# One perceiver kernel: linear and local stage in one block, first projection moved among the last linear batches, last shift on TensorE, output stored in three parts

**Profile.** The page is one execution under the profiler, slowest core; times in us unless marked ns, Lnnn a source line. Parts: engine busy times, 40 slices in busy tenths (PEclk is TensorE's granted clock), DMA queues, the critical chain, the costliest instruction groups (busy, mean ns, idle before and its releaser), DMA issues.

```text
span 2272.2 us, 49686 instructions
## 1 busy us (share of the span) xinstructions
PE 2110.1 (93%) x16354; PEld 1711.6 (75%) x16354; DVE 1704.8 (75%) x4834; ACT 1338.1 (59%) x3908; POOL 494.2 (22%) x274
## 2 busy tenths in 40 slices
PE   3899999999997757899999999999999999999986
PEld 3677877877875435788888888888888888888875
DVE  5777676676673557889888978897889788988872
ACT  1667466566563015567666766676667666766661
POOL 2111011011100012323222322232223222322210
PEclk9999999999998878899999999999999999999998
DMA  3000000000000400011111111111111111111000
GB/s 113 6 11 1 6 11 1 6 11 1 19 12 12 137 0 11 13 45 36 32 50 50 31 33 50 50 31 33 50 48 33 33 50 46 36 31 50 13 13 21
DMA packets 47107, 70.12 MB, mean 31 GB/s; under 512 B 9078, under 2 KB 33828, under 8 KB 46628
## 3 DMA queue, kind: packets, MB, share of 16 engines
q1 hardware_dynamic: 44516, 62.34, 9.0%
q10 hardware_dynamic: 2368, 4.98, 0.6%
HBM read 50.54 MB, written 1.05 MB: 23 GB/s over the span
## 4 chain that ended last, share of the span: by engine, by line
PE 55%; issue 2%; ACT 2%; DVE 1%; DMA 1%; POOL 0%; SPq 0%; DVEq 0%; ACTq 0%; POOLq 0%
PE ps_loc L1559 17%; PE ps_loc L1665 10%; PE ps_loc L1636 7%; PE ps_loc L1675 5%; PE ps_loc L1598 4%; PE ps_loc L1609 4%; PE ps_loc L1625 4%; PE ps_loc L1578 3%; DMA late<-y_all 1%; ACT prob_loc L1806 0%; PE ps_loc L1647 0%; DMA w_raw<-in_ffn_Wqkv_dram 0%; PE ps_loc L1542 0%; ACT L1838 0%; POOL rnorm L2289 0%
## 5 line engine op out<-in xcount | busy, mean ns | idle before, releaser
L2289 POOL TENSOR_TENSOR rnorm<-norm_floor,half_loc 128x32 f32<-128x32 f32 x48 | 302.4, 6301 | 620.1 <-DVE norm_floor L1979 498.2
L1559 PE MATMUL ps_loc<-w_high,xT 128*128 128x512 f32 x1152 | 379.1, 410 | 5.4 <-DVE w_low L1968 3.8
L1806 ACT ACTIVATE prob_loc<-prob_loc,top_loc 128x128 f32<-128x128 f32 x768 | 298.4, 398 | 39.8 <-DVE top_loc L2043 36.8
L1665 PE MATMUL ps_loc<-xnT_loc,w 128*128 128x256 f32 (+1 forms) x1056 | 252.7, 385 | 2.4 <-DVE kT_loc L2109 1.2
L658 ACT ACTIVATE prob<-prob,new_top 128x256 f32<-128x256 f32 x512 | 252.1, 496 | 0.0
L1559 PEld LDWEIGHTS ps_loc<-w_high,xT 128*128 128x128 f32 x1152 | 204.7, 189 | 55.7 <-issue 11.8
L2043 DVE CUSTOM_DVE_ANT_0 prob_loc<-ps_loc,const,rnorm 128x128 f32<-128x128 f32 x768 | 218.9, 345 | 27.1 <-PE ps_loc L1598 25.4
L840 DVE CUSTOM_DVE_ANT_0 prob<-ps_cross,bias 128x256 f32<-128x256 f32 x512 | 185.0, 420 | 67.3 <-PE ps_cross L440 52.8
L1798 ACT ACTIVATE qT_loc<-ps_loc 128x512 f32<-128x512 f32 x96 | 57.4, 598 | 302.1 <-PE ps_loc L1578 302.1
L1559 PE MATMUL ps_loc<-w_low,xT 128*128 128x512 f32 x576 | 228.4, 397 | 0.0
L1665 PEld LDWEIGHTS ps_loc<-xnT_loc,w 128*128 128x128 f32 (+1 forms) x1056 | 191.4, 190 | 28.9 <-DVE kT_loc L2109 2.4
(11 more groups left out here) (184 smaller groups left out, 4324.8 us busy)
## 6 DMA issues: line engine op xcount, KB each, us to landing
w_raw<-in_ffn_Wqkv_dram SPq DMA_DIRECT2D x24, 512.0 KB, 5.4
v_mid<-v_loc SPq DMA_DIRECT2D x48, 256.0 KB, 3.6
w_raw<-in_ffn_Wqkv_dram SPq DMA_DIRECT2D x24, 256.0 KB, 4.0
wo<-in_ffn_Wo_dram SPq DMA_DIRECT2D x24, 256.0 KB, 3.7
w<-in_ffn_W_dram SPq DMA_DIRECT2D x12, 341.0 KB, 4.0
w<-in_ffn_W_dram SPq DMA_DIRECT2D x6, 640.0 KB, 5.2
ctx_raw<-in_ctx_dram SPq DMA_DIRECT2D x12, 256.0 KB, 2.6
w<-in_ffn_W_dram SPq DMA_DIRECT2D x12, 256.0 KB
```

Source lines behind the costliest of these rows:

```text
L1559: ins = pe.matmul(ps[:, DENSE + j % 2, :], xT[:, px, kk, t * P:(t + 1) * P], wqkv[pw][:, kk, col:col + 512], start=kk == 0 and n == 0, sto ...
L1665: ins = pe.matmul(ps[0:n, DENSE + m % 2, part * T:(part + 1) * T], w1[:, kk, col:col + n], xnT[:, kk, :], start=kk == 0, stop=kk == KD - 1)
L1806: ins = act.activation(pr, pr, ACT.Exp, bias=top[:, h, t:t + 1], scale=-1.0, accum_out=total[:, h, t:t + 1])
L2289: pool.tensor_tensor(rnorm[:, b % 2, t, :], norm2_floor[:, :], half[:, :], ALU.pow).then_inc(rnorm_done, 8)
```

**Starting point.**

| | value |
|---|---|
| median of 3 runs | 2274.18 us (2271.08 to 2274.73) |
| the profiled execution, its own time | 2274.03 us |
| span in the trace | 2272.2 us |
| mean granted TensorE clock | 0.972 |
| TensorE busy | 2110.1 us (93%) |
| VectorE busy | 1704.8 us (75%) |
| ScalarE busy | 1338.1 us (59%) |
| GpSimd busy | 494.2 us (22%) |

**Reference program.**

```python
x = x + cross_attention(x, ctx, mask)
# linear attention, per batch; LN is a layer norm over the 256 columns
n = LN(x)
q = n + n @ Wq + bq
k_s, v_s = n + n @ Wk[s] + bk[s], n + n @ Wv[s] + bv[s]      # s = 0, 1
state = prod_s(k_s^T v_s / 1024)                              # per head of 16, block diagonal
x = x + (LN(q @ state) * ln_g + ln_b) @ Wo + bo
y = LN(x)
# six local layers: 16 heads of 64, window 64
def attn(y):
    q, k, v = y @ Wqkv           # 256 x 3072
    q, k = l2norm(q), l2norm(k)  # then scales and rotation
    return local_attention(q, k, v) @ Wo
for i in range(6):               # shift: right half of the columns moved down by one row
    y = y + attn(shift(y))
    y = y + ffn(shift(y))        # LN, 256 -> 2 x 682, gelu gate, 682 -> 256
out = x + y
```

**Patch.** The linear stage's functions are called from inside the local block, so that the blocks of the linear stage and of the store are gone. The semaphores' starting values are set at the end of the cross attention. The first linear statistics no longer wait for the bias loads. The transposes, the twelve projection products and the rotation of batch 0 of the first layer are issued among the operations of the linear batches 3 and 4. The low part of the first layer's weights is computed by GpSimd, not VectorE. In the last slot the moved copy of the last batch is made by three matmuls against a shifted identity into PSUM; the shifted identity is a slice of the constants that begins one column ahead of the identity, so that every constant lies one column (4 bytes) further on. The sum of x and y for batches 0 to 2 is taken between the gates of the last feed-forward, that of the last batch in two tiles straight from PSUM, and each of the three parts is stored by a DMA of its own. The v tiles of even and odd batches are now two tensors, and several tiles lie elsewhere in SBUF, which is not shown. The diff, cut to its core (the functions of the linear stage are otherwise moved as they were; ScalarE's and the remaining functions of GpSimd are in the new order of calls):

```diff
-C_ID = 0
+C_LATE = 0
+C_ID = C_LATE + 1
...
                 chunks(sp, attended(sp, b, word), load)
             sp.wait_ge(w_split, 2 * KD)
             k.load_linear_weights(sp)
+            begin_at(sp, U, k.lin_counts)
+            begin_at(sp, B * U, k.layer_counts)
+            begin_at(sp, B * U, (k.wqk_in, k.wv_in, k.wo_in, k.w1_in, k.w2_in))
...
+        def moments(src):
+
+            hold(dve, dve_held)
+            for t in range(TT):
+                ins = dve.bn_stats(stats[:, t, :], src(t))
+            ch.link(ins)
+            hold(dve, dve_held)
+            for t in range(TT):
+                ins = dve.bn_aggr(mv[:, t, :], stats[:, t, :])
+            ch.link(ins)
+            dve.tensor_scalar(var[:, :], mv[:, :, 1], EPS, None, ALU.add).then_inc(ln_var, 1)
+
+        def normal(src, dst, n):
+            dve.wait_ge(ln_rstd, n + 1)
+            for t in range(TT):
+                ins = dve.tensor_scalar(dst(t), src(t), mv[:, t, 0:1], rstd[:, t:t + 1], ALU.subtract, ALU.mult)
+            return ins
+
+        def norm_x(u, b, n):
+            moments(lambda t: xt(b, t))
+            dve.wait_ge(xnT_full, u)
+            dve.wait_ge(kv_done, u)
+            normal(lambda t: xt(b, t), lambda t: xn[:, t, :], n).then_inc(xn_ready, U)
...
+            ins.then_inc(q_done, U)
+
+        def keys_values_out(u, s):
+            if s == 0:
+                dve.wait_ge(bias_in, 80)
                 dve.wait_ge(xn_ready, u + U)
                 dve.wait_ge(st_full, u)
...
-            dve.wait_ge(bias_in, 80)
-            first = Chain(dve, dve_step)
...
     LAYER = B * U
...
-        v = sb("v_loc", [P, 2, TT, INNER])
+        v_even = sb("v_even", [P, TT, INNER])
...
-        prob = sb("prob_loc", [P, 2 * RING, TT, P])
...
+        ps = k.banks("ps_loc", ctx)
+        y_out = k.layer_counts[-1]
+        with ExitStack() as shared:
+            linear = linear_parts(k, ps, y_out, lambda name, shape, dt=F32: k.sb(name, shape, dt, shared))
+        linear_sync, linear_tensor, linear_scalar, linear_vector, linear_gpsimd, linear_finished = linear
+        v = (v_even, sb("v_odd", [P, TT, INNER]))
+        prob = sb("prob_loc", [P, 2 * RING, TT, P])
+        pT = sb("pT", [P, 2, 2, TT, P])
+        xn = sb("xn_loc", [P, TT, D])
+        xnT = sb("xnT_loc", [P, KD, T])
         gate = sb("gate", [P, 2, T])
-        ps = k.banks("ps_loc", ctx)
+        k.lin_place.close()
+        qT = k.sb("qT_loc", [P, PAIRS, T], F32, ctx, "right")
+        kT = k.sb("kT_loc", [P, PAIRS, T], F32, ctx, "right")
+        oT, uT = qT, kT
 
         DENSE, WIDE_OUT, FFN_OUT, TURN, OUT = 0, 2, 3, 6, 7
         TURN_QK = (4, 5, 2, 3)
+        FINISHED = [slice(0, (B - 1) * TT)] + [slice(t, t + 1) for t in range((B - 1) * TT, B * TT)]
...
 
             def shift(L, b):
 
                 sp.wait_ge(y_mid, L + U * (b + 1))
                 sp.dma_start(late[1:P, b * TT:(b + 1) * TT, :], k.y[0:P - 1, b * TT:(b + 1) * TT, P:D]).then_inc(late_in[b], 16)
-                sp.dma_start(late[0:1, b * TT + 1, :], k.y[P - 1:P, b * TT, P:D]).then_inc(edge_in[b], 16)
...
-                shift(L, 3)
                 if not last:
+                    shift(L, 3)
                     k.load_layer_weights(sp, i + 1, "wo")
...
+            out = k.io["out"].rearrange("b (t p) c -> p (b t) c", p=P)
+            for n, tiles in enumerate(FINISHED):
+                sp.wait_ge(x_sum, n + 1)
+                sp.dma_start(out[:, tiles, :], k.x[:, tiles, :]).then_inc(out_done, 16)
+            sp.wait_ge(out_done, 16 * len(FINISHED))
...
+                    if before_last and t == 0:
+                        shift_last(a + U)
                 ins.then_inc(f2_full, U)
+
+            def shift_last(a):
+
+                pe.wait_ge(y_mid, a + U)
+                pe.wait_ge(pT_done, a + U)
+                pe.wait_ge(edge_set, 1)
+                for t in range(TT):
+                    parts = [(k.const[:, C_LATE:C_LATE + P], t)] + [(w_raw[:, 0, 0:P], t - 1)] * t
+                    for n, (move, src) in enumerate(parts):
+                        ins = pe.matmul(ps[:, TURN, t * P:(t + 1) * P], move, k.y[:, (B - 1) * TT + src, P:D],
+                                        start=n == 0, stop=n == len(parts) - 1)
+                ins.then_inc(late_full, 1)
+
+            def narrow_last(a):
+
+                pe.wait_ge(u_done, a + U)
+                for t, bank in enumerate((FFN_OUT, WIDE_OUT)):
+                    if t == 0:
+                        pe.wait_ge(y_out, a - U + LAYER + U)
+                    for m in range(FM):
+                        ins = pe.matmul(ps[:, bank, 0:D], uT[:, m, t * P:(t + 1) * P], w2[:, m, :],
+                                        start=m == 0, stop=m == FM - 1)
+                    ins.then_inc(f2_half, 1)
...
-                    narrow(f, fb)
+                    narrow(f, fb, not ahead)
...
+            lin_turn_xn, queries, keys_values, states, lin_out, turn_yn, lin_project_out = linear_tensor(pe)
+            pe.wait_ge(k.lin_wq_in, 16)
+            pe.wait_ge(k.lin_wkv_in, 64)
+            lin_turn_xn(U)
+            queries(U)
+            keys_values(U, 0)
+            keys_values(U, 1)
+            states(U)
+            lin_turn_xn(2 * U)
+            lin_out(U)
+            queries(2 * U)
+            keys_values(2 * U, 0)
+            turn_yn(U)
+            keys_values(2 * U, 1)
+            lin_project_out(U)
+            states(2 * U)
+            lin_turn_xn(3 * U)
+            lin_out(2 * U)
+            queries(3 * U)
             turn_x(LAYER, 0)
+            keys_values(3 * U, 0)
             pe.wait_ge(zeros_set, 3)
-            for j in range(SLOTS):
-                project(LAYER, 0, j)
+            project(LAYER, 0, 0)
+            turn_yn(2 * U)
+            project(LAYER, 0, 1)
+            keys_values(3 * U, 1)
+            lin_project_out(2 * U)
+            project(LAYER, 0, 2)
+            states(3 * U)
+            project(LAYER, 0, 3)
+            lin_turn_xn(4 * U)
+            lin_out(3 * U)
+            project(LAYER, 0, 4)
+            queries(4 * U)
+            keys_values(4 * U, 0)
+            project(LAYER, 0, 5)
+            turn_yn(3 * U)
+            project(LAYER, 0, 6)
+            keys_values(4 * U, 1)
+            lin_project_out(3 * U)
+            states(4 * U)
+            project(LAYER, 0, 7)
+            project(LAYER, 0, 8)
+            lin_out(4 * U)
+            project(LAYER, 0, 9)
+            project(LAYER, 0, 10)
+            turn_yn(4 * U)
+            project(LAYER, 0, 11)
             turn_x(LAYER + U, 1)
+            lin_project_out(4 * U)
+            linear_finished(pe)
             layer(LAYER, True, False)
...
-            narrow(f, B - 1)
+            narrow_last(f)
...
-            x_out(LAYER)
+            lin_xn_out(U)
+            lin_xn_out(2 * U)
             for h in range(4):
                 weights_high(LAYER, h)
-            for j in range(SLOTS):
+            yn_out(U)
+            for h in range(4, 8):
+                weights_high(LAYER, h)
+            lin_xn_out(3 * U)
+            x_out(LAYER)
+            for h in range(8, PIECES):
+                weights_high(LAYER, h)
+            qkv_out(LAYER, 0, 0)
+            yn_out(2 * U)
+            for j in range(1, 4):
                 qkv_out(LAYER, 0, j)
-                for h in (2 * j + 4, 2 * j + 5):
-                    if h < PIECES:
-                        weights_high(LAYER, h)
-                if j in (3, 7):
-                    squares(LAYER, j // 4)
+            lin_xn_out(4 * U)
+            squares(LAYER, 0)
+            for j in range(4, 6):
+                qkv_out(LAYER, 0, j)
+            yn_out(3 * U)
+            for j in range(6, 8):
+                qkv_out(LAYER, 0, j)
+            squares(LAYER, 1)
+            for j in range(8, 11):
+                qkv_out(LAYER, 0, j)
+            yn_out(4 * U)
+            qkv_out(LAYER, 0, 11)
             x_out(LAYER + U)
...
-            def moments(a, b, shifts):
+            def halves(b, t, last):
+
+                return (k.y[:, b * TT + t, 0:P], ps[:, TURN, t * P:(t + 1) * P] if last else late[:, b * TT + t, :])
+
+            def moments(a, b, shifts, last=False):
 
                 dve.wait_ge(y_mid, a + U)
-                dve.wait_ge(late_in[b], shifts)
-                dve.wait_ge(edge_in[b], shifts)
+                if last:
+                    dve.wait_ge(late_full, 1)
+                else:
+                    dve.wait_ge(late_in[b], shifts)
                 for t in range(TT):
-                    for n, part in enumerate(halves(b, t)):
+                    for n, part in enumerate(halves(b, t, last)):
                         ins = dve.bn_stats(stats[:, t, n, :], part)
...
                 add_attention(a, b)
+                if not ahead:
+                    moments(a, b, None, last=True)
...
-            dve.wait_ge(zeros_set, 1)
```

(174 more changed lines are left out.)

379 lines of the change are left out of this document (161 added, 218 removed).

**Outcome.** The kernel now needs 1.6% less time.

| | before | after |
|---|---|---|
| median (lowest to highest) | 2272.63 us of 4 (2269.3 to 2274.73) | 2235.26 us of 4 (2229.51 to 2239.0) |
| the profiled execution, its own time | 2274.03 us | 2229.51 us |
| span in the trace | 2272.2 us | 2227.7 us |
| mean granted TensorE clock | 0.972 | 0.984 |

A forecast was written before the change was run, and what follows sets the result against it. Ahead of the first slot neither TensorE nor VectorE limits alone, with waiting between them; at the end a chain of single steps sets the time. 2274.2 - 33 - 12 gives about 2229 us, range 2217 to 2243.

The forecast's parts named there:

- The main cause, ahead of the first slot: Before the first attention slot: first transposes of q and k at 850 us, not 883.38; 33 us saved together.
- TensorE's unchanged 93 us of busy time: Up to the first transposes: no matmul goes away; 93 us of TensorE work would fit into 117 us, four fifths busy.
- the weight split: Between linear start and first transposes: it moves from VectorE to GpSimd, within the 33 us; no size of its own.
- The bias wait: Start of the linear stage: VectorE stands 8.00 us for bias loads; about 7 us come off the path.
- The end: Chain of single steps at the kernel's end: shift, matmuls, last sum and store together save 12 us.
- the moved copy on TensorE: Last slot: normalization, held by the shift's DMA until 2238.78 us, begins about 5 us sooner with the shift on TensorE.
- The clock's share in the 44 widening matmuls: End: TensorE idles less ahead of the 44 matmuls, which took 12.13 us; about 2.5 us more saved.
- The sum and the store: End: last sum leaves the path but for a quarter-sized step, store carries an eighth of the bytes: 2 and 2.5 us.
- The layers between: The six layers from 883 to 2229 us: they should keep their time.
- The rival named by the forecast: Six layers: tables, identity and tiles lie elsewhere; 4% slower operations would cost 54 us, giving 2283; chance of slower 0.02.

**Why the prediction was right, and where its terms were off.**

The prediction said 2229 us, from 2217 to 2243, faster; measured were 2235 us by the median and 2229.5 in the profiled execution.

**The main cause, ahead of the first slot.** Forecast were 33 us by an earlier start of the linear stage and by filling its last batches with the first projection and rotation; the traces have 35.0 us (first transposes at 848.4 us, forecast 850, before 883.4). With only the order put back, so that the first projection and rotation follow the last linear batch, the transposes came at 867.6 us and the kernel took 2250.3 us against 2232.0 beside it: the interleaving is the main cause, with 19.2 us of the 35.0. Five traces with the changed order need 115.8 to 120.5 us from the first linear statistics to the first transposes, and 135.0 us with the old order, so that by single traces it is 14.5 to 19.2 us. The other 15.8 us, split by marks in the two traces, are 5.5 up to the linear stage's last addition (the start that no longer waits for the bias loads), 6.9 from there to the first projection product (no block boundary, where TensorE had waited 7.5 us, and no wait of 3.0 us for the split weights), and 3.4 from there to the first norms. No run separates the boundary from the split.

**The reason given for it was off in two places that cancelled.** The forecast put TensorE's unchanged 93 us of busy time into 117 us at four fifths busy. TensorE was busy 71% of 116.4 us, less than forecast, and it got by with that as the same matmuls took 82.9 us: filled gaps raised the granted clock over the stretch from 0.80 to 0.90 of 2.4 GHz. So less waiting gave 23.5 us and the clock 10.5, and the forecast knew nothing of the second; that its 850 us came so near is in part luck. The 10.5 us hold the luck of one trace too: in other traces of the same order these matmuls took up to 87.8 us and the stretch was longer by as much. What the forecast took for fixed work isn't: in these traces a matmul's time depends on how idle the engine was before. Timeline of the kernel before, four transposes after 7.5 us without work:

```profile
843.90 1.12 PE L1542 MATMUL ps_loc<-const,y_all 128*128 128x128 f32 x4 [7.54 <-SPq L125]
```

Timeline of the changed kernel, four transposes in a filled place:

```profile
808.71 0.66 PE L1218 MATMUL ps_loc<-const,lin_yn 128*128 128x128 f32 x4 [1.19 <-DVE lin_yn L1270]
```

Four transposes take 1.12 us in the one and 0.66 in the other; the granted clock from 840 to 850 us was 0.50 before (1.2 GHz) and 1.00 from 800 to 810 us after (2.4 GHz). The Trainium skill, "TensorE: Matmul & The Clock Gate", Part 1: The HAM clock gate, says that the array's clock is gated to half when the engine has been idle; these rows agree.

**What the forecast of VectorE missed.** It took the weight split as gone from VectorE. The split's 7.7 us went, but three of eight pairs of normalizations from SBUF ran beside GpSimd's pieces and took 2.50 to 2.62 us each, undisturbed 0.73; the eight pairs together took 11.4 us in place of 5.9. So about 5.6 us, nearly three quarters of the relief, came back. The Trainium skill, "SBUF — State Buffer", Who interferes with whom, states that VectorE, in a mode that takes both of its ports, and GpSimd contend for a shared port pair: the first to issue holds it for the whole instruction, and the other fully blocks. The ends of these operations agree, each 0.15 us behind that of a piece, and normalizations that read PSUM kept their 0.54 us beside the pieces. That the pieces would do less harm elsewhere in GpSimd's order was not tried.

**The bias wait.** That the first linear statistics no longer wait for the bias loads was forecast as about 7 us off the path. The first statistics begin 8.35 us sooner (732.6 for 741.0), of which 5.5 had reached the last linear addition where the old order was kept; with the wait alone put back into the changed kernel the transposes came 6.6 us later. The forecast of this term was right by the traces; the median of the kernel's time with that wait, 2235.5 us, is too scattered to show it.

**The end.** Forecast were 12 us by the moved copy on TensorE and by the split sum and store; the trace has 12.5. By its steps: the matmuls behind the normalization begin 9.6 us after the last attention and not 15.4, so 5.8 us where 5 were forecast. The clock's share in the 44 widening matmuls was forecast as 2.5 us and was 0.7 in the profiled execution (12.13 to 11.41 us) but 2.3 in the second (9.85): that term is luck within these bounds. With the copy given back to the DMAs the end part took 38.3 us, and 36.7 with the constants moved back as well, and not 30.3 or 28.8. The sum and the store were forecast as 4.5 us and gave 6.0: from the end of the last matmul of the kernel to the end of the span it takes 2.6 us, before 8.6. Both parts were larger than was taken: from the last addition's end to the end of the span it is 2.2 us with a store of 128 KB, before 5.5 us with 1 MB, and the last addition on the path takes 0.42 us, not a quarter but less than a fifth of the 2.29.

**The layers between** were to keep their time; they lost 3.0 us. The rival named by the forecast, that operations are slower since tables and tiles lie elsewhere, was right that the place costs time, wrong in how, and far off in size (54 us, where the stretches named next sum to 2.6). With the constants moved back by their one column the stretches that had grown by 0.84 us once and by about 0.35 us in each of five layers were as short as before. No operation of VectorE, ScalarE or GpSimd was slower by it: the DMA that copies the moved half landed after 8.6 us, not 7.8, and VectorE waited for it. With the tile that takes the copy moved on by another 32 bytes it landed after 8.3 us. The last slot's further 1.5 us weren't in a second execution (47.7 us, before 47.3, the profiled one 48.8). The first slot gave 2.2 us back (from its transposes to its added attention 51.6 us, before 53.8), but that is not sure either: with the same code there it took 51.6 us in three traces at a granted clock of 0.96 or 0.97, and 53.9 to 54.3 us in four at 0.83 to 0.91.

**The 6 us between forecast and median** aren't a wrong term of the change. The traced marks sum to 44.5 us, 0.5 less than forecast, and the traced execution was the fastest of its four. The eight executions of the changed kernel on two occasions ran from 2226.8 to 2239.2 us, and the time goes with the mean granted clock, 0.986 for the fastest and 0.979 to 0.980 for the three slowest. In a third kernel with the same code ahead of the first slot that stretch took 4.6 us more, with matmuls 4.9 us longer busy. A time read from one trace leaves this out. In which stretches the executions of 2239 us lose it stays open, for none of them was traced. The four traces with the changed kernel's order and end show where such time can go: 5.1 us in the matmuls ahead of the first slot (82.7 to 87.8), 2.4 in the first slot (51.6 or 54.0), 2.0 in the last one (47.3 to 49.3) and 1.7 in the 44 widening matmuls (9.85 or 11.5).

**What to carry to other kernels.**

Two stages that each leave TensorE waiting for VectorE gain twice when they are interleaved: the gaps close and, as the engine isn't idle as long, its matmuls run at the higher clock; so size the gain by the granted clock and busy time of the stretch, not by idle time alone. Work moved from VectorE to GpSimd isn't free for VectorE when it starts right behind a small operation for which VectorE waits and VectorE then works from SBUF (here about 5.6 of 7.7 us came back). At the end of a kernel, where nothing overlaps, replace a small copy by DMA (7.8 us here) by a few matmuls with a shifted identity if TensorE is free, and store finished parts early. When a constant grows by one column, look at where the tiles behind it begin: a DMA whose landing sets a wait may show it.

**What the runs showed of the hardware that was not expected.**

- The same SBUF to SBUF copy (127 KB and 0.5 KB) landed 7.8 us, 8.6 us and 8.3 us after its second part was issued, with the tile that takes it at its old place, and 32 and 64 bytes further on (distances reckoned from the code). The rule behind it wasn't found.
- VectorE's normalization of an SBUF tile took 1.24 to 1.37 us beside one weight piece of GpSimd (1.26 to 1.34 us) and 0.41 us without; from PSUM it took 0.54 us, beside a piece too.
- The same 336 or 337 matmul records ahead of the first slot took 93.4 us in the kernel before (clock 0.80) and 82.9 us in the changed one (0.90), which has other gaps between them, and 87.8 us (0.86) in another trace with the changed kernel's order.
